# Residual and shared expert stored early, routed rows added to the output by accumulating transfers

**Profile.** How to read it: one execution, slowest core, us unless ns; L and a number is a source line. 1 busy time by engine, 2 the same in 40 slices (tenths; PEclk the granted TensorE clock), 3 DMA queues, 4 the chain that set the end, 5 groups by cost and what they waited for, 6 DMA issues and landing times.

```text
span 526.1 us, 11175 instructions
## 1 busy us (share of the span) xinstructions
PE 470.6 (89%) x3558; PEld 371.6 (71%) x3559; DVE 336.7 (64%) x856; ACT 224.4 (43%) x384; POOL 232.9 (44%) x420
## 2 busy tenths in 40 slices
PE   2756999999999999997999997999999999999940
PEld 2533555465656555576778887999999999999940
DVE  5568668787888798376765754444544444554467
ACT  3211665766566666764244532323323333332300
POOL 8505113354478656785377100334433433443340
PEclk9975899999999999999999999999999999999995
DMA  3836303153041401216941117677777777777595
GB/s 106 243 123 223 122 4 123 65 139 128 28 142 45 158 28 63 104 46 210 306 113 46 37 39 273 242 250 283 283 278 263 256 285 288 260 265 284 200 318 192
DMA packets 56907, 90.23 MB, mean 172 GB/s; under 512 B 8667, under 2 KB 34322, under 8 KB 56722
## 3 DMA queue, kind: packets, MB, share of 16 engines
q1 hardware_dynamic: 48134, 72.11, 38.7%
q0 software_dynamic: 4736, 10.05, 6.2%
q10 hardware_dynamic: 4000, 7.61, 4.4%
HBM read 21.72 MB, written 13.08 MB: 66 GB/s over the span
## 4 chain that ended last, share of the span: by engine, by line
PE 47%; DVE 6%; issue 1%; ACT 1%; ACTq 1%; DVEq 0%
PE ps_b L1929 13%; PE ps_mx L1901 10%; PE ps_s L1901 10%; PE ps_s L1838 6%; PE ps_mx L1814 3%; PE ps_o L1814 3%; PE ps_o L1893 2%; DVE y_in L1304 1%; DVE x L1293 1%; DVE y_in L1301 1%; ACTq L1505 1%; DVE hid_s L1115 1%; DVE tok_s L969 0%; DVE x_all L1268 0%; ACT act_g L1473 0%
## 5 line engine op out<-in xcount | busy, mean ns | idle before, releaser
L715 POOL DMA_INDIRECT results<-x_all x76 | 73.9, 973 | 144.2 <-DVE x_all L1268 132.1
L1529 ACT ACTIVATE act_g<-ps_mx 128x512 f32<-128x512 f32 x76 | 45.5, 598 | 110.9 <-PE ps_mx L1901 110.1
L1262 DVE TENSOR_TENSOR hid<-act_g,ps_s 128x512 f32<-128x512 f32 x76 | 52.2, 687 | 61.0 <-ACT act_g L1529 34.8
L784 DVE TENSOR_REDUCE mx<-ps_mx 128x4 f32<-128x1024 f32 x60 | 73.1, 1218 | 17.3 <-PE ps_mx L1618 17.3
L1353 ACT ACTIVATE probs<-ps_s 128x1024 f32<-128x1024 f32 x64 | 65.4, 1022 | 39.3 <-PE ps_s L1649 38.8
L661 POOL DMA_INDIRECT rows_sorted<-x_all,pos x64 | 65.1, 1017 | 26.2 <-issue 16.6
L1929 PE MATMUL ps_b<-w_down,hid 128*128 x608 | 74.2, 275 | 0.9 <-DVE x_all L1268 0.9
L1901 PE MATMUL ps_mx<-rowsT,h2T 128*128 128x256 f32 x456 | 69.3, 287 | 2.6 <-DVE rowsT L1255 2.1
L1929 PEld LDWEIGHTS ps_b<-w_down,hid 128*128 128x128 f32 x608 | 70.8, 192 | 1.1 <-issue 1.1
L1668 PE MATMUL ps_o<-probs,V 128*32 128x256 f32 x512 | 69.8, 393 | 0.0
L1901 PE MATMUL ps_s<-rowsT,h2T 128*128 128x256 f32 x456 | 65.9, 279 | 0.0
(11 more groups left out here) (277 smaller groups left out, 714.2 us busy)
## 6 DMA issues: line engine op xcount, KB each, us to landing
h2T<-w_gate SPq DMA_DIRECT2D x38, 512.0 KB
h2T<-w_up SPq DMA_DIRECT2D x38, 512.0 KB
x_all<-rows_sorted SPq DMA_DIRECT2D x38, 130.0 KB, 2.3
y_in<-results SPq DMA_DIRECT2D x8, 512.0 KB, 9.1
QS<-split_q_hi SPq DMA_DIRECT2D x14, 256.0 KB
KS<-split_k_hi SPq DMA_DIRECT2D x14, 256.0 KB
x<-in_L_attn_x_dram SPq DMA_DIRECT2D x1, 2048.0 KB, 8.5
h2T<-h2c SPq DMA_DIRECT2D x8, 256.0 KB, 2.7
```

The lines of the kernel that those rows point to most:

```text
L715: pool.indirect_dma_start(results, bass.IndirectOffsetOnAxis(ap=rows_in[k][:, m, ID_COL:ID_COL + 1].bitcast(U32), axis=0), y_rows[k][:, m, ...
L784: dve.tensor_reduce(mx[h][:, c // 2, :].rearrange("p (e g) -> p e g", e=2)[:, :, 2 * (c % 2):2 * (c % 2) + 2], bank, AX.X, ALU.max)\
L1262: dve.tensor_tensor(hid[par][:, 2 * h:2 * h + 2, :].rearrange("p c t -> p (c t)"), act_g[h][:, :], up_ps[h], ALU.mult)\
L1529: act.activation(act_g[h][:, :], gate_ps[h], ACT.Silu).then_inc(s["silu_done"], 1)
```

**Old kernel.**

| what | value |
|---|---|
| time, median of 3 runs | 527.18 us |
| time of the profiled execution | 527.84 us |
| its span in the trace | 526.1 us |
| TensorE busy | 470.6 us (89%) |
| VectorE busy | 336.7 us (64%) |
| ScalarE busy | 224.4 us (43%) |
| GpSimd busy | 232.9 us (44%) |
| granted TensorE clock, mean | 0.959 |

**Reference program.**

```python
def reference(...):                     # x is [16, 256, 128] f32
    x = x + ga * attention(layernorm(x) * (1 + ca) + sa)
    h = layernorm(x) * (1 + cb) + sb
    logits = h @ router_w.T             # 7 experts
    top_vals, top_idx = top_k(logits, 2)
    top_w = softmax(top_vals)
    mixed = sum of top_w[k] * swiglu(h, expert top_idx[k]) for k in 0, 1   # hidden 512
    mixed = mixed + swiglu(h, shared expert)
    return x + gb * mixed               # gb: one row of 128 for each of the 16 blocks
```

**Change tried.** After each pair's shared expert result is added to `x2`, ScalarE stores `x2` to the output: six pairs in the loop over the closing phase, the last two after the first groups of the routed phase have been started. At the end, VectorE waits until these stores have landed, sums the two routed rows of each token, and multiplies by the gate with `x2` as destination. GpSimd, behind its last scatter, issues for each pair a transfer from `x2` to the output with an add at the destination.

```diff
-        def store_rows(eng, g):
-            eng.wait_ge(s["f_out"], g + 1)
+        def store_base(eng, g):
+            eng.wait_ge(s["s_added"], g + 1)
             eng.dma_start(out_v[:, 2 * g:2 * g + 2, :], x2[:, 2 * g:2 * g + 2, :]).then_inc(s["out_done"], DMA)
...
             for g in range(PAIRS):
                 load_results(sp, g)
-            for g in range(0, PAIRS, 2):
-                store_rows(sp, g)
             results_in(sp)
-            sp.wait_ge(s["out_done"], DMA * PAIRS)
+            sp.wait_ge(s["added_out"], DMA * PAIRS)
...
             for j in range(GROUPS // RING * RING, GROUPS):
                 store(j // RING, j % RING)
+
+            pool.wait_ge(s["out_done"], DMA * PAIRS)
+            for g in range(PAIRS):
+                pool.wait_ge(s["f_gated"], g + 1)
+                pool.dma_start(out_v[:, 2 * g:2 * g + 2, :], x2[:, 2 * g:2 * g + 2, :], accum_op=ALU.add)\
+                    .then_inc(s["added_out"], DMA)
...
-            def add_rows(g):
-                dve.wait_ge(s["f_gated"], g + 1)
-                rows = x2[:, 2 * g:2 * g + 2, :].rearrange("p q (r d) -> p (q r) d", r=2)
-                dve.tensor_tensor(rows, rows, y_in[:, g, :, 0:D], ALU.add).then_inc(s["f_out"], 1)
-
...
+            dve.wait_ge(s["out_done"], DMA * PAIRS)
             for g in range(PAIRS):
                 sums = y_in[:, g, :, 0:D]
                 dve.wait_ge(y_loaded[g], DMA)
                 dve.tensor_tensor(sums, sums, y_in[:, g, :, D:2 * D], ALU.add).then_inc(s["f_sum"], 1)
                 dve.wait_ge(s["f_sum"], g + 1)
                 sums4 = sums.rearrange("p (q r) d -> p q r d", q=2)
-                dve.tensor_tensor(sums4, sums4, gb_of(g), ALU.mult).then_inc(s["f_gated"], 1)
-                add_rows(g)
+                dve.tensor_tensor(x2[:, 2 * g:2 * g + 2, :].rearrange("p q (r d) -> p q r d", r=2), sums4, gb_of(g), ALU.mult)\
+                   .then_inc(s["f_gated"], 1)
...
                     if c == 1 and g + 1 < PAIRS:
                         tokens_high(g + 1, 1 - g % 2)
                     split_part(g, c)
+                store_base(act, g - 2)
...
             rows_high(0, 0)
             silu(0, True)
             rows_high(1, 1)
+            for g in range(PAIRS - 2, PAIRS):
+                store_base(act, g)
...
             silu(GROUPS - 1)
 
-            for g in range(1, PAIRS, 2):
-                store_rows(act, g)
```

More of the change, by code:

```diff
@@ L261, in program @@
             y_stored0 y_stored1 y_stored2 y_stored3 y_stored4 y_stored5 y_loaded0 y_loaded1 y_loaded2 y_loaded3
-            y_loaded4 y_loaded5 y_loaded6 y_loaded7 f_sum f_gated f_out
+            y_loaded4 y_loaded5 y_loaded6 y_loaded7 f_sum f_gated added_out
             out_done""".split()
```

**Outcome.** The edit cost 0.82% of the run time.

The kernel after takes 530.56 us, the kernel before 526.19 us, both the median of 20 runs. The ratio is 1.0082, with a 95% interval of 1.0061 to 1.0102: slower by 3.2 to 5.4 us.

What follows compares the result with a forecast made beforehand. VectorE was taken to bound the closing stage: -5.5 us for its residual adds and +1.9 us for accumulating transfers make -3.6 us; with 0.3 us for early stores, -3 us. Forecast 524.2 us, range 519.5 to 530.

Steps and rivals of the forecast that it cites:

- VectorE saves 5.5 us: Closing stage: removing the residual add from VectorE saves 8 x 0.69 = 5.5 us, all on the path.
- The early stores cost 0.3 us: Before the closing stage: issuing the early stores (2 MB) on ScalarE was counted at 0.3 us.
- GpSimd's issue takes about 1 us: Closing stage: GpSimd issues an accumulating transfer in about 1 us, as for the scatter at 509.52 us.
- GpSimd catches up if one accumulate takes less than VectorE's 1.38 us per pair; at 1.5 us it is about a microsecond late: Closing stage: GpSimd, free near 510.6 us with two pairs waiting, catches up below 1.38 us; at 1.5 us it sets the end.
- An accumulating transfer lands after 4.5 us: Last transfer: 4.5 us taken, near the top of 3 to 5 us, against 2.6 us before; adds 1.9 us.
- The end comes when the last transfer has landed: End of kernel: the sum counted 4.5 us after the last gated rows, near 518.0 us, and no term after landing.
- The strongest way to the other side: Closing stage: eight accumulates drain serially at 2.4 us from 510.6 us, about 4.5 us late; slower by over 1%: 0.12.

**Why the prediction was wrong.**

The main cause: the change made GpSimd the last engine to work, and so laid open the drain with which GpSimd ends a program. After the last accumulating transfer had landed, at 524.4 us, SyncE waited 3.9 us more for it, and the span ended at 528.6 us. The closing stage, from VectorE's first closing sum to the end of the span, went from 19.1 to 23.7 us, a loss of 4.6 us, in line with the medians (526.19 to 530.56 us). That this cost belongs to the late end of GpSimd and to nothing that it moves is shown by the kernel before with one 0.20 us memset on GpSimd behind VectorE's last operation: its closing stage takes 24.3 us instead of 19.1, and its time is 1.0103 of before (1.0039 to 1.0166).

The second cause, nearly as large, is the pace of transfers that add: it used up what VectorE gave. With the add in the transfers left out, GpSimd still sending them, the closing stage took 20.6 us instead of 23.7. With plain stores by SyncE and ScalarE it took 14.7 us. From before to after, by the measured stages: 19.1 - 4.4 (VectorE's shorter chain) + 5.9 (the end moved to GpSimd, drain laid open) + 3.1 (the add) = 23.7 us. The split depends on the order in which the costs are taken away, since a late landing hides part of the drain. Either cost alone would have eaten VectorE's gain: 20.6 us without the add, about 19.8 us without the drain, against 19.1.

In the prediction's own terms, the saving of 5.5 us on VectorE was 5.8. From VectorE's last operation to the end it allowed 4.5 us, against 2.6 before. It took 528.6 - 515.65 = 13.0 us: 8.8 us to the last landing, 4.3 more than allowed, and 4.2 us from there to the end, for which the sum had no term.

Point by point:

- **VectorE saves 5.5 us.** Right: its chain fell from 16.5 to 10.7 us, 5.8 us, and with plain stores by SyncE and ScalarE 4.4 us of that reached the end.
- **The early stores cost 0.3 us.** Too high, and of no weight: alone, in the kernel before, they gave a ratio of 0.9976 (0.9946 to 1.0006).
- **GpSimd's issue takes about 1 us.** Right in what counts. One issue lasted 2.48 us in the median, but they overlap: four whose rows were waiting started 0.76 us apart, and the last 0.5 us after VectorE's last operation.
- **GpSimd catches up if one accumulate takes less than VectorE's 1.38 us per pair; at 1.5 us it is about a microsecond late.** Wrong by the prediction's own figures: eight that start at 510.6 us and are to meet 518.0 us have (518.0 - 510.6) / 7 = 1.06 us each, and at 1.5 us the eighth is 3.1 us late. Landings followed one another after 1.39 us, no quicker than VectorE, so the line of transfers that had built up by the first landing was never worked off.
- **An accumulating transfer lands after 4.5 us.** This term failed on size: the last took 8.3 us. The prediction priced it as if it stood alone, but it was the sixth in the line, and 6 x 1.39 us is 8.3 us. The first had landed only at 514.7 us, when the loads of the routed rows had just ended (513.9 us); whether they held it up was not taken apart. The pace comes from the add: 196 GB/s with full engines, against 399 GB/s when the add is left out, where the last transfer landed after 2.4 us. The page Collectives: The Full Stack of the Trainium skill, section "The bandwidth ceiling: the fold count and why AG ≠ RS ≠ AR", reports 32.35 GB/s for a reduce-scatter between four ranks and 62.28 GB/s for an all-gather, which only copies, a factor of 1.93, and puts it down to the two sources that an add reads. The factor of 2.0 here agrees; that a second read causes it no run here shows.
- **The end comes when the last transfer has landed.** This is the step that failed on the mechanism, for want of a term: the closing drain of GpSimd was put at nothing, and the end came 4.2 us behind the last landing, against 0.5 us before. By an estimate from this trace, without the drain the stage would have ended at about 524.7 us, 19.8 us after the first sum, 0.7 us above before: within 1%, as forecast, though not the gain of 3 us.
- **The strongest way to the other side, transfers one behind another at 2.4 us each, 531.7 us.** Near in time, and partly by luck. The transfers did go one behind another, but 1.39 us apart and not 2.4, and without the drain they would have cost about 0.7 us; the drain, which this path lacked too, made up the rest. Its sum is also off by itself: 510.6 + 8 x 2.4 is 529.8 us, not 530.5. The range ended at 530 us, short of the 530.56 us measured, since this path stood outside it.

The missing term could have been read ahead. In the trace of the kernel before, the closing drain of GpSimd lasted from 508.0 to 518.8 us, when its last scatter had been issued at 510.5 us; those of SyncE and ScalarE took 13 and 156 ns. It was off the path only because VectorE worked longer.

**What to carry to other kernels.**

Before work is moved onto an engine at the end of a kernel, read the closing lines of every engine, also those of engines that are done early: what an engine does after its last instruction is free only while another ends later. Here GpSimd had to be done some 8 us before the end, 10 us with accumulating transfers, and up to that point it could help: two pairs of eight shortened the closing stage from 19.1 to 17.8 us. An add in a transfer is not free either: here the transfer engines moved such data at half the rate of plain data, in a stage in which they also bring in loads. And transfers that stand in a line are priced by the line, not by the time of one alone.

**What the runs showed of the hardware.**

GpSimd's closing drain, from the end of its last instruction and from the landing of its last transfer (start of its issue plus its time to landing, to about 0.1 us):

| kernel | last work of GpSimd | drain ends after the last instruction, us | after the last landing, us |
|---|---|---|---|
| before, one late memset | memset | 7.3 | landed long before |
| before, one late 64 KB transfer | plain transfer | 7.4 | 5.8 |
| after, add left out | plain transfer | 7.9 | 6.2 |
| before | scatter | 8.3 | 3.6 |
| before, early stores added | scatter | 8.3 | 3.6 |
| plain stores by SyncE and ScalarE | scatter | 8.4 | 3.6 |
| after | accumulating transfer | 9.9 | 4.0 |
| two pairs accumulated | accumulating transfer | 10.5 | 3.7 |

The numbers fit the later of two ends: 7.3 to 7.9 us after the last instruction (memset and plain transfers), and 3.7 to 4.0 us after the last landing (accumulating transfers). With the scatters, 8.3 and 3.6 us, the two lie too close to be told apart. That is a reading of eight kernels and not a mechanism; what the drain does in that time no row shows.

The issue of a transfer by GpSimd lasted 0.59 us for a plain one of 64 KB, 0.71 us for a plain one of 256 KB, and 1.36 to 2.84 us for the same 256 KB with an add. The long ones overlap: with rows waiting, they start 0.76 us apart (four in 2.3 us), the plain ones of 256 KB 0.73 us apart. So the duration of an issue is not its price in GpSimd's time. Whether the longer ones have more to work out, or wait for full transfer engines, was not taken apart.
